# Second routing: router logits as extra columns of the second attention's folded scores and values

**Trace summary.** The page is one execution under the profiler, slowest core; times in us unless marked ns, Lnnn a source line. Parts: engine busy times, 40 slices in busy tenths (PEclk is TensorE's granted clock), DMA queues, the critical chain, the costliest instruction groups (busy, mean ns, idle before and its releaser), DMA issues.

```text
span 575.7 us, 9196 instructions
## 1 busy us (share of the span) xinstructions
PE 492.8 (86%) x3294; PEld 396.8 (69%) x3294; DVE 323.8 (56%) x1125; ACT 241.1 (42%) x477; POOL 242.2 (42%) x354
## 2 busy tenths in 40 slices
PE   2799893779779977987995499999899899999997
PEld 2558483769456726684884299998653778799997
DVE  4866427845896733688741146642775944433334
ACT  2653744324245541345560054421545295344440
POOL 5771866455335012366777515663760340000000
PEclk9799897559758997995598699999999999999999
DMA  9999710311850066700011212113500000000002
GB/s 279 336 201 206 249 58 12 99 38 32 291 172 1 0 172 166 213 1 0 29 52 49 83 54 81 40 37 126 179 2 0 2 1 2 0 1 1 1 2 73
DMA packets 56861, 48.04 MB, mean 83 GB/s; under 512 B 6082, under 2 KB 47240, under 8 KB 56688
## 3 DMA queue, kind: packets, MB, share of 16 engines
q1 hardware_dynamic: 53728, 42.06, 26.2%
q0 software_dynamic: 2656, 4.88, 2.7%
q10 hardware_dynamic: 432, 0.52, 0.3%
HBM read 35.21 MB, written 12.82 MB: 83 GB/s over the span
## 4 chain that ended last, share of the span: by engine, by line
PE 60%; DVE 24%; POOL 6%; issue 5%; DMA 3%; ACT 2%; ACTq 0%; POOLq 0%; DVEq 0%; SPq 0%
PE ps L1248 10%; PE ps L1186 6%; DVE st L1628 5%; PE ps L1069 4%; PE ps L1071 4%; PE ps L1070 4%; POOL tok L2309 3%; PE ps L822 3%; PE ps L709 3%; PE ps L752 3%; PE ps L762 2%; DVE mv L1631 2%; PE ps L845 2%; PE ps L825 2%; DVE mx L1666 2%
## 5 line engine op out<-in xcount | busy, mean ns | idle before, releaser
L2058 DVE SCALAR_TENSOR_TENSOR x<-ps,gate,x 128x128 f32<-128x128 f32 x128 | 36.0, 344 | 54.8 <-PE ps L1248 54.8
L1248 PEld LDWEIGHTS ps<-moe_w,big 128*128 128x128 f32 x512 | 61.1, 192 | 3.9 <-issue 1.7
L1515 ACT ACTIVATE big<-ps,col 128x512 f32<-128x512 f32 x64 | 42.2, 689 | 48.2 <-PE ps L1071 48.1
L1248 PE MATMUL ps<-moe_w,big 128*128 128x128 f32 x512 | 61.4, 275 | 0.9 <-DVE x L2047 0.9
L2400 POOL DMA_INDIRECT res<-qT,dest x43 | 42.2, 981 | 41.2 <-DVE qT L2033 26.7
L709 PE MATMUL ps<-con,xn 128*128 128x128 f32 x148 | 29.3, 332 | 28.1 <-ACT xn L1451 15.3
L1507 ACT ACTIVATE big<-ps 128x320 f32<-128x320 f32 x56 | 24.3, 439 | 59.2 <-PE ps L1071 59.0
L709 PEld LDWEIGHTS ps<-con,xn 128*128 128x128 f32 x148 | 20.5, 171 | 38.8 <-DVE xn L1646 34.8
L2199 POOL TENSOR_SCALAR rstd<-mv 128x4 f32<-128x4 f32 x36 | 9.2, 256 | 80.5 <-DVE mv L1631 79.5
L1363 ACT ACTIVATE xT<-ps 128x512 f32<-128x512 f32 x41 | 24.1, 590 | 45.2 <-PE ps L709 45.2
L1186 PE MATMUL ps<-moe_w,big 128*128 128x128 f32 x344 | 41.3, 275 | 0.6 <-ACT big L1507 0.6
(11 more groups left out here) (345 smaller groups left out, 1197.7 us busy)
## 6 DMA issues: line engine op xcount, KB each, us to landing
ring<-in_ew SPq DMA_DIRECT2D x20, 256.0 KB, 4.7
moe_w<-in_m0w SPq DMA_DIRECT2D x16, 256.0 KB, 6.2
moe_w<-in_m2w SPq DMA_DIRECT2D x16, 256.0 KB, 5.8
tok<-zero SPq DMA_DIRECT2D x1, 2580.0 KB, 27.7
big<-tok SPq DMA_DIRECT2D x7, 322.5 KB, 2.8
res<-zero SPq DMA_DIRECT2D x1, 2048.0 KB, 28.6
moe_w<-in_ew SPq DMA_DIRECT2D x8, 256.0 KB, 5.7
big<-res SPq DMA_DIRECT2D x4, 512.0 KB, 5.7
```

Of the source, the lines that this page charges most:

```text
L1248: last = mm(ps[7 - i % 2 if i >= B else 6 + i % 2][:, cols(c)], big[:, FC * (e % 2) + f, i % B, cols(c)], w[:, e, F + P * f:F + P * f + P] ...
L1515: A(big[:, 2 * (e % 2) + f, t, :], bank[:, :], ACT.Gelu, bias=V("m3b1", 2 * e + f)).then_inc(h_act, 1)
L2058: last = v.scalar_tensor_tensor(out=x[:, C * t + c, :], in0=bank[:, cols(c)], scalar=gate[:, C * t + c, e:e + 1], in1=x[:, C * t + c, :], ...
```

**Timings so far.**

| | before |
|---|---|
| time, median of 3 runs | 578.73 us (578.64 to 579.26) |
| the profiled execution: its own time / its span | 577.52 us / 575.7 us |
| PE busy | 492.8 us (86%) |
| DVE busy | 323.8 us (56%) |
| ACT busy | 241.1 us (42%) |
| POOL busy | 242.2 us (42%) |
| mean granted TensorE clock | 0.896 |

**Reference program.**

```python
h = layernorm(x)
scores = (h @ Wq.T) @ (ctx @ Wk.T).T / sqrt(64)          # masked
x = x + softmax(scores) @ (ctx @ Wv.T) @ Wout.T
xf = layernorm(x).reshape(2048, 128)
logits = xf @ w_g                                         # 8 experts
topv, topi = top_k(logits, 2)
...                                # rank of each token in its expert, capacity 640
h = gelu(einsum('ecd,edh->ech', exp_batches, c_fc))
x = x + combine(h @ c_proj)
```

**Patch.** The eight router columns are appended to the folded scores of `L2` (`x` times the centred weight) and to its folded values (what the attention adds to `x`, times the same weight). The logits of the summed `x` are then the sum of both parts: the first is copied to `lg` beside the scores, the second added in `choose`. The turn of `x` and the router products after the attention go. The order of the last stages is written out for each engine; the deviations of tiles 2 and 3 are computed in one go over eight columns. Folding the values gets five more products and three more VectorE operations, folding the keys one more.

```diff
-        ("stats", "out2", "x", "also"), ("turn", "x", D, None, None), ("router", "wr2"), ("count", "m2"), ("place", "m2"), ("turn", "xs", D, None, None)]
-CHOICE = SEQ2.index(("router", "wr2"))
+        ("choose",), ("stats", "out2", "x", "also"), ("router", "wr2"), ("count", "m2"), ("turn", "xs", D, None, None)]
+CHOICE = SEQ2.index(("choose",))
...
-        KF = {n: sb("kf_" + n, [P, B, ATT[n]["R"]]) for n in ("L1", "L2")}
-        VF = {"L1": sb("vf_L1", [P, B, D]), "L2": sb("vf_L2", [P, B, 2 * D])}
+        KF = {"L1": sb("kf_L1", [P, B, ATT["L1"]["R"]]), "L2": sb("kf_L2", [P, B, NK + E])}
+        VF = {"L1": sb("vf_L1", [P, B, D]), "L2": sb("vf_L2", [P, B, 2 * D + 2 * E])}
+        vf_turned = xT[:, 1, :]
...
# TensorE
                 for b in range(B):
-                    last = mm(ps[4][:, cols(b)], vf_t["L2"][:, b, :, :].rearrange("p c k -> p (c k)"), wout2[:, :], start=True, stop=True)
+                    mm(ps[4][:, cols(b)], vf_t["L2"][:, b, :, :].rearrange("p c k -> p (c k)"), wout2[:, :], start=True, stop=True)
+                mm(ps[5][:, :], wout2[:, :], vf_t["L2"].rearrange("p b c k -> p (b c k)"), start=True, stop=True).then_inc(f_mm, 1)
+                pe.wait_ge(centred, 2)
+                pe.wait_ge(f_sb, 3)
+                for b in range(B):
+                    last = mm(ps[1][:, E * b:E * b + E], vf_turned[:, cols(b)], W("wr2"), start=True, stop=True)
                 last.then_inc(f_mm, 1)
...
-            wavefront(make, SEQ2, None, CHOICE)
+            stages = staged(make, SEQ2)
+            skewed(stages[:CHOICE], SEQ2)
+            *_, counted, rows_turned = stages
+            for t in range(B):
+                counted(t)
+                rows_turned(t)
...
# ScalarE
+            *_, scaled, _, rows_turned = stages
+            for t in range(2):
+                scaled(t)
+                rows_turned(t)
+            for t in range(2, B):
+                scaled(t)
+            for t in range(2, B):
+                rows_turned(t)
...
# VectorE
+                        both = ps[2 * t + 1][:, 0:C * (NK + E)].rearrange("p (c n) -> p c n", c=C)
+                        s_ = both[:, :, 0:NK].unsqueeze(2)
+                        v.tensor_copy(lg[:, chunks(t), :], both[:, :, NK:])
...
+            def choose():
+                out_k = n["out"]
+
+                def stage(t):
+                    dve.wait_ge(out_mm, 4 * out_k + t + 1)
+                    for j in range(2):
+                        mine = slice(C * t + 2 * j, C * t + 2 * j + 2)
+                        i = v.tensor_tensor(lg[:, mine, :], lg[:, mine, :], ps[2 * t + j][:, 2 * D:2 * D + 2 * E].rearrange("p (c e) -> p c e", c=2), ALU.add)
+                    link(i)
+                    first_largest(lg[:, chunks(t), :], oh[:, chunks(t), :], chunks(t))
                 return stage
...
                 dve.wait_ge(f_mm, 3)
+                v.tensor_copy(vf_turned, ps[5][:, :]).then_inc(f_sb, 1)
                 v.tensor_copy(VF["L1"][:, :, :], ps[3][:, :].rearrange("p (b d) -> p b d", b=B))
...
+                dve.wait_ge(f_mm, 4)
+                for c in range(2):
+                    i = v.tensor_scalar(VF["L2"][:, :, 2 * D + E * c:2 * D + E * c + E], ps[1][:, 0:B * E].rearrange("p (b e) -> p b e", b=B),
                                         K("parity")[:, c:c + 1], None, ALU.mult)
                 i.then_inc(f_sb, 1)
...
-            wavefront(make, SEQ2, "mix", CHOICE)
+            stages = staged(make, SEQ2)
+            skewed(stages[:CHOICE], SEQ2, "mix")
+            choose_, summed, _, placed_, _ = stages[CHOICE:]
+            summed(0)
+            summed(1)
+            choose_(0)
+            placed_(0)
+            summed(2)
+            summed(3)
+            choose_(1)
+            placed_(1)
+            choose_(2)
+            choose_(3)
+            placed_(2)
+            placed_(3)
...
# GpSimd
+                    pair = k == PAIRED and t == 3
+                    if pair:
+                        pool.wait_ge(var_ready[2], k)
+                    tt = slice(C * (t - pair), C * t + C)
...
-                    g_.tensor_tensor(rstd[:, tt], rstd[:, tt], half[:, :], ALU.pow).then_inc(rstd_ready[t], 1)
+                    g_.tensor_tensor(rstd[:, tt], rstd[:, tt], half[:, 0:C * (1 + pair)], ALU.pow).then_inc(rstd_ready[t], 1)
...
+            _, deviation, _, sent_away, _ = stages[CHOICE:]
+            deviation(0)
+            deviation(1)
+            sent_away(0)
+            deviation(3)
+            for t in range(1, B):
+                sent_away(t)
```

More of the change, by code:

```diff
@@ L141, in turns, with staged, skewed @@
     return sum(len(tiles_of(i)) for i in range(k)) + sum(i <= t for i in tiles_of(k))
-def wavefront(make, seq, late=None, rising=None):
-    stages = [make[name](*how) if name in make else None for name, *how in seq]
+def staged(make, seq):
+    return [make[name](*how) if name in make else None for name, *how in seq]
+def skewed(stages, seq, late=None):
     for step in range(len(stages) + B - 1):
@@ L151, in wavefront @@
             order = order[1:] + order[:1]
-        if rising and step >= rising:
-            order = list(range(B))
         for t in order:
@@ L156, in wavefront @@
                 stages[step - t](t)
+def wavefront(make, seq, late=None):
+    skewed(staged(make, seq), seq, late)
 SQUARES = [("L0v", 128), ("L0so", 128), ("L0q", 128), ("L0k", 128), ("L0mv", 128), ("L0o", 128),
@@ L351, in build @@
         rstd = sb("rstd", [P, B * C])
-        half = sb("half", [P, C])
+        half = sb("half", [P, 2 * C])
         early = sb("early", [P, 1])
@@ L545, in build, with rstds @@
         done0["last"] = done0["m2"] + PLACED["m2"]["n"] * PLACED["m2"]["nb"]
+        PAIRED = sum(q[0] == "stats" for q in SEQ0 + SEQ1 + SEQ2)
+        def rstds(t, k):
+            return k - (t == 2 and k >= PAIRED)
         def soft(name, t):
@@ L677, in _ @@
             wout = {"L0so": W("L0v"), "L0o": W("L0o"), "CBo": W("CBo"), "L3o": W("L3o")}
-            wr = {k: W(k) for k in ("wr0", "wr2", "wr3")}
+            wr = {k: W(k) for k in ("wr0", "wr3")}
             def turn(src, width, affine, fold):
@@ L859, in fscore @@
             def fscore(name):
-                k, R = n["turn"] - 1, ATT[name]["R"]
+                k, R = n["turn"] - 1, KF[name].shape[2]
                 n["smax"] += 1
@@ L865, in stage @@
                     pe.wait_ge(xT_ready, turns(k, t))
-                    pe.wait_ge(f_sb, 3)
+                    pe.wait_ge(f_sb, 5)
                     for q in range(C):
@@ L892, in router @@
                 k = n["turn"] - 1
-                n["normed"] += name == "wr2"
+                if name == "wr2":
+                    n["normed"] += 1
+                    return None
                 def stage(t):
                     pe.wait_ge(xT_ready, turns(k, t))
-                    if name == "wr2" and t == 0:
-                        pe.wait_ge(centred, 2)
                     for c in range(C):
@@ L1400, in stage @@
                     act.wait_ge(s_max[t], smax)
-                    act.wait_ge(rstd_ready[t], norm)
+                    act.wait_ge(rstd_ready[t], rstds(t, norm))
                     for q in range(C):
@@ L1643, in stage @@
                 def stage(t):
-                    dve.wait_ge(rstd_ready[t], k)
+                    dve.wait_ge(rstd_ready[t], rstds(t, k))
                     for c in range(C - ACT_SHARE):
@@ L1683, in stage @@
                     dve.wait_ge(s_mm[t], smax)
-                    s_ = ps[2 * t + 1][:, 0:C * ATT[name]["R"]].rearrange("p (c h k) -> p c h k", c=C, h=H)
+                    if name == "L1":
+                        s_ = ps[2 * t + 1][:, 0:C * ATT[name]["R"]].rearrange("p (c h k) -> p c h k", c=C, h=H)
+                    else:
+                        both = ps[2 * t + 1][:, 0:C * (NK + E)].rearrange("p (c n) -> p c n", c=C)
+                        s_ = both[:, :, 0:NK].unsqueeze(2)
+                        v.tensor_copy(lg[:, chunks(t), :], both[:, :, NK:])
                     mask = bc(madd_t[:, t, :, :], [P, C, H, NK], [2]) if name == "L1" else bc(madd2[:, t, :], [P, C, H, NK], [1, 1])
@@ L1746, in stage @@
                         first_largest(lg[:, chunks(t), :], oh[:, chunks(t), :], chunks(t))
-                    elif name == "wr3":
+                    else:
                         v.tensor_copy(lg[:, chunks(t), :], s_).then_inc(lg_read, 1)
-                    else:
-                        link(v.tensor_copy(lg[:, chunks(t), :], s_))
-                        first_largest(lg[:, chunks(t), :], oh[:, chunks(t), :], chunks(t))
+                return stage
+            def choose():
[7 more added lines that the diff above has]
+                    first_largest(lg[:, chunks(t), :], oh[:, chunks(t), :], chunks(t))
                 return stage
@@ L1905, in _ @@
             make = dict(count=count, stats=stats, scale=scale, turn=turn, score=score, maxima=maxima, fscore=fscore, fsoft=fsoft, router=router,
```

(29 more changed lines are left out.)

**Predicted.** GpSimd's 32 token sends were taken to bound the kernel, TensorE waiting for the last. First send -3.3, interruption + 0.6 and folding + 0.2 gave -2.5 us, so 576.2 us, range 574.8 to 578.0.

**Effect.** New time over old: 0.9929, so faster.

| | before | after |
|---|---|---|
| time, median of 5 runs each | 578.64 us (578.30 to 579.26) | 574.98 us (573.43 to 576.04) |
| ratio, 95% interval | | 0.9929 (0.9906 to 0.9953) |
| the profiled execution: its own time / its span | 577.52 us / 575.7 us | 573.43 us / 571.6 us |
| PE busy | 492.8 us | 483.7 us |
| POOL busy | 242.2 us | 241.6 us |

The change made the kernel 0.7% faster: 3.7 us between the medians, 4.1 by the ratio, where 2.5 were forecast. The profiled execution after was the fastest of its five, so the difference of the two spans, 4.1 us, is a little more than the medians show.

What follows compares the result with a forecast made beforehand.

Steps and rivals of the forecast that it cites:

- What bounds the kernel there: Around the change, GpSimd's 32 token sends (31.9 us) bind; the end moves with the first send and the sends' interruptions.
- That the removed turns and products save nothing by themselves: On TensorE, removed turns and products save nothing more, since it waits anyway, idle 12.34 us until the last send landed.
- The first send, 3.3 us earlier: On GpSimd, the first send starts near 273.7 instead of 276.97, as the 1.68 us wait and tile 2's 2.0 go.
- The four copies of logits beside the scores: On VectorE before the first send, four added copies cost 0.19 us each, 0.8 in all.
- The wait for tile 0's counts: On VectorE before placing tile 0, a wait for the counts that nothing now covers costs about 0.7 us.
- The additions of the two parts of the logits: On VectorE before the first send, one more addition costs 0.2 us.
- the send followed the start of placing: Placing tile 0 starts near 272.4, its five operations end near 273.4, and the first send starts near 273.7.
- The interruption of the sends by the deviations of tiles 2 and 3, 0.6 us longer: Between GpSimd's sends, the paired deviation's power over eight columns instead of four adds up to 1.0 us, taken as 0.6.
- The folding, 0.2 us: Before the fetched rows, VectorE's added folding work of some 2.2 us meets 2.04 us idle, so about 0.2 us shows.
- The sum: For the whole kernel, first send, interruption and folding give -3.3 + 0.6 + 0.2 = -2.5 us.
- The strongest way to the other side: Count waits and longer power delay tiles 1 to 3's sends, folding hits fetched rows: 3.3 lost, 1.5 more, 580.2 us; slower 0.07.

**Why the prediction was right in its mechanism and too small in its size.**

The kernel became faster because GpSimd's 32 sends of routed rows, for the last of which TensorE waits, start 4.06 us earlier (at 272.91 us of the profile instead of 276.97): with three idle operations on GpSimd that held the first send about where it had been the kernel took 579.26 us beside 578.96 before the change, and the whole gain was gone.

- **What bounds the kernel there: right.** The prediction said that the end moves with the first send and with what interrupts the sends. TensorE waited 12.34 us for the last of them before and still waits 9.81 us after. The last send came 3.55 us earlier in the traces, the kernel 3.7 us faster in the medians.
- **That the removed turns and products save nothing by themselves: right.** With 16 turns and 16 products put back unread, TensorE was busy for 496.9 us, more than the 492.8 before the change, and the kernel still ran at 0.9951 of the time before (0.9929 to 0.9973). What was lost against the changed kernel's 0.9929 goes with the last send, 1.13 us later since three sends took longer beside VectorE's operations. The page Perfetto Trace Analysis of the Trainium skill, in the section Optimization Strategy, tells to find the gaps on an engine and to determine what blocks it there. This case's traces agree: TensorE was busy for 86%, but its gap of 12.34 us was ended by the last send, so that GpSimd, busy for 42%, set the end.
- **The first send, 3.3 us earlier: mis-sized, it was 4.06.** This is the step that failed. VectorE came to placing tile 0 (computing the slots of its tokens) at 271.12, and 272.4 was forecast. Three terms made most of that difference. The four copies of logits beside the scores were priced as a sum of their durations, 0.8 us, but cost 0.2 on the path: from tile 0's scores to tile 0's sum VectorE took 10.34 us before (255.13 to 265.47) and 10.52 after (254.97 to 265.49). The wait for tile 0's counts was 0.36 instead of 0.7. The additions of the two parts of the logits stand where a copy stood, and the next operation starts 0.25 us behind their start instead of 0.22 behind the copy's, so that they cost 0.03 more and not 0.2. Against these, the send followed the start of placing by 1.79 us (271.12 to 272.91) and not by 1.3.
- **The interruption of the sends by the deviations of tiles 2 and 3, 0.6 us longer: nearly right.** The power over eight columns took 1.67 us where one over four took 1.04, and the interruption grew by 0.76, from 2.49 to 3.25. With the two deviations computed one after the other it was 4.40.
- **The folding, 0.2 us: too much.** The added work on the folded values was priced at 2.2 us, and VectorE reached its next operation some 1.8 us later (145.01 before, 146.67 after, where the trace after is otherwise 0.13 us ahead). The 2.04 us that VectorE had idle there took that up. TensorE's next turn started at 150.38 instead of 148.80, but VectorE began on the fetched rows at 147.60 instead of 147.94, and the second routing began where it had (267.63 beside 267.61).
- **The sum.** With the measured sizes, -4.06 + 0.76 + 0 is -3.3 us; the sends behind the interruption were in all 0.25 us shorter, which makes the 3.55. The prediction had no term for these 0.25: they come from where VectorE's operations fall beside the sends (the longest of them took 1.35 us before and 1.11 after), and are luck. Forecast were -3.3 + 0.6 + 0.2 = -2.5. The 0.5 us between the 3.55 and the 4.1 of the spans lies behind the last send, in a stretch that varied by 2.3 us between the profiles, so it can't be put down to the change. The 574.98 us measured lie just above the low end of the forecast range, 574.8; the ratio applied to the 578.73 us that the prediction started from gives 574.6, just below it.
- **The strongest way to the other side** was that the bare waits for counts would hold up the sends of tiles 1 to 3. In the changed kernel none did. But with the written order on the kernel before, and tile 1's counts behind other tiles' products, it came about: GpSimd stood 3.07 us for tile 1's slots, and the kernel took 1.0013 of the time before.

Where the gain comes from can be split by the last send's place, counted from tile 0's deviation. The columns in the old order bring 1.52 us of it and 0.9975 of the time; the new order with the products, once tile 1's count is early enough, 1.71 us and 0.9979; both together 3.57 us and 0.9929. The two parts add up within half a microsecond. By time alone, the intervals of both partial runs reach 1.0001 and 1.0004. So the split is shown by the traces, not by the times.

Two things made the copies cheap. The timeline shows the first, from tile 0's scores to tile 0's sum, before and then after:

```profile
255.13 0.29 DVE L1687 TENSOR_TENSOR big<-ps,madd 128x128 f32<-128x128 f32 x1 [0.42 <-PE ps L869]
...
265.47 0.74 DVE L1613 TENSOR_TENSOR x<-x,ps 128x256 f32<-128x256 f32 x2
```

```profile
254.97 0.19 DVE L1721 COPY lg<-ps 128x32 f32<-128x32 f32 x1 [0.43 <-PE ps L882]
255.07 0.28 DVE L1724 TENSOR_TENSOR big<-ps,madd 128x128 f32<-128x128 f32 x1
...
265.49 0.74 DVE L1645 TENSOR_TENSOR x<-x,ps 128x256 f32<-128x256 f32 x2
```

The copy takes 0.19 us, but the operation behind it starts 0.10 after the copy's start; for the four copies that is 0.07 to 0.10 each, 0.4 in all. The second thing, which took back half of this, was argued from rows, not tried. In the stretch with the scores, VectorE's operation on tile 2 ends 0.14 or 0.15 us behind GpSimd's, with or without a copy ahead of it:

```profile
260.11 1.26 POOL L2266 TENSOR_TENSOR moe_r<-moe_w,ring_r 128x512 fp32r<-128x512 f32 x1
260.11 1.40 DVE L1689 TENSOR_TENSOR big<-big,mx 128x128 f32<-128x128 f32 x1
```

```profile
260.13 1.27 POOL L2338 TENSOR_TENSOR moe_r<-moe_w,ring_r 128x512 fp32r<-128x512 f32 x1
260.24 1.31 DVE L1726 TENSOR_TENSOR big<-big,mx 128x128 f32<-128x128 f32 x1
```

It starts 0.13 us later and takes 0.09 less; on tile 3 it takes 0.62 instead of 0.72, and on tiles 0 and 1 0.29 us in both kernels. A copy ahead of such a wait is paid out of the wait.

**What to carry to other kernels.**

Where one engine issues a long row of transfers back to back and everything behind waits for the last, the price of a change is read from three places: when the first transfer starts, what is put between two of them, and what makes a single one longer; the work removed from other engines counts only as far as it stands ahead of that first transfer. Write out the order of the engines that feed it, and look at each in-order queue for work of later tiles that stands ahead of what the next transfer needs. Added small operations are priced by the idle time and the waits that they run into, not by the sum of their durations.

**What the runs showed of the hardware.**

An indirect send that begins while VectorE works on two operands in SBUF, the on-chip memory, takes longer, by a little less than what is left of that operation. With a 128x512 operation on VectorE (0.68 to 0.69 us) begun 0.07 us ahead, sends took 1.46 and 1.47 us instead of 0.97; with one begun 0.12 ahead 1.41, 0.34 ahead 1.19, 0.44 ahead 1.10, and 0.67 ahead 0.97. A copy of the same size out of PSUM, where TensorE writes, that had begun 0.17 us ahead left the send at 0.97. When the send begins ahead of such an operation, neither takes longer, as in the timeline of the changed kernel:

```profile
298.11 0.97 POOL L2381 DMA_INDIRECT tok<-r,to_slot  x1 [0.31 <-issue]
298.13 0.70 DVE L2027 TENSOR_TENSOR kr<-xT,qTR 128x512 fp32r<-128x512 f32 x1
```

The page SBUF — State Buffer of the Trainium skill, in the section Who interferes with whom, says that a VectorE instruction with two SBUF inputs contends with a GpSimd instruction that reads SBUF, and that the order of issue decides who blocks. The traces agree where VectorE began first, with at most 0.5 us as the price of one send here; where the send began first, they show no wait on either side.

GpSimd's power took 1.04 us for 128x4 and 1.67 us for 128x8, so that one go over eight columns saves 0.4 us of two.

The profiles differ by up to 3.2 us in when the second routing begins (266.4 to 269.6) and by up to 2.3 us in the stretch after the last send, for the same instructions there. That is as much as the effects under study; within one trace their places are read to a tenth of a microsecond. The longest stretch after the last send, 257.25 us, is the one with the lowest granted TensorE clock in its first 30 us, a mean of 0.75. There TensorE, after a wait of 11.68 us for the last send, worked at 1.2 GHz (granted clock 0.50) until about 334; in the kernel before, after its wait of 12.34, the clock was back at 2.4 GHz (1.00) from 326 to 329 and again from 333. That the clock makes the difference was not tried.
